# Norm, router and scatter of the first expert layer moved from their own stage into the attention loop

## The chip, the cores and the metric

One core of a Trainium2 chip runs one program. Its engines are TensorE (PE; PEld is its weight load), VectorE (DVE), ScalarE (ACT), GpSimd (POOL) and SyncE (SP), each with an in-order queue of its own. The metric is the device time in microseconds of one execution; three runs of the kernel before gave 1678.68 to 1683.46, with a median of 1678.73.

## The reference

Four residual layers work on x, 2 sequences of 2048 tokens with 128 features. The change touches the end of the first and the start of the second.

```python
x = x + attn_a(layernorm(x))   # 16 heads of 64, rotary, a window of 128 tokens before each block
x = x + ffn(layernorm(x))      # 8 experts, the best two of each token
x = x + attn_b(layernorm(x))   # one head of 128, full attention over a sequence
x = x + ffn(layernorm(x))      # the same experts again

def ffn(x):                                       # token by token
    probs = softmax(x @ w_router)                 # 8 numbers
    topk_w, topk_idx = top_k(probs, 2)
    return sum(topk_w * (gelu(x @ w1[e] + b1[e]) @ w2[e] + b2[e]) for e in topk_idx)
```

## The kernel before

The kernel is written by hand, engine by engine; engines meet by semaphores that count, and stages are blocks, at whose ends all engines meet. Tokens are held in 32 tiles of 128, four tiles make a superblock, 8 superblocks in all.

**The attention stage** (`window_stage`) loops over the superblocks with one hardware loop per engine (`Fori(0, NSB)`); its body is written out for the 8 chunks c (two heads each) of a superblock and the 4 slots b (one tile each) of a chunk. Chunk c of superblock sb is unit u = 8 sb + c, so there are 64 units. The order in each queue is the order in the body. TensorE in slot b: scores of three slots ahead (L507), transposes of the probabilities of the next slot (L517), then one of the projections for two units ahead in slots 0 to 2 (L477, L495) or, in slot 3, the transposed sums (`turn_sums`, L538, which wait for POOL's spread rb) and the output projection (L547), and the values (L530). DVE: the masked maxima of the scores (L666), in slot 0 the normalisation of the unit before, in slots 1 and 2 the rotary halves (`swap_halves` L675, `times_cos` L679) and the kept values (L685), in slot 2 the inverted sums. ACT: exponentials (L598), copies of the transposes (L606), and the projections' biases (L612, L618) or the sums' copy (L628). POOL, once per unit (`unit`): copies of the last keys and values (L809, L812), the rotary product and sum of Q (L787, L794), the spread of the inverted sums (L802), product and sum of K. POOL also adds the output bias and takes the next superblock's x at chunk 6 (L779, L774), and makes a low half of x at chunk 3 (L766). SP meanwhile writes zeros into both buffers `xg` of the two expert layers (L753), to one semaphore. At chunk 1 of the next superblock DVE adds the attention output into x (`add_out`, L705); for the last superblock it does so behind the loop.

**The seam** is one small block (POOL writes the token numbers into `xw`, L1409) and then `norm_stage` with `router=True`. SP fetches the expert weights `w1` and `w2` at its start (L196). For each superblock: DVE takes statistics (L212 to L223), ACT the root (L347), DVE normalises into `xw` (L228, L233), TensorE transposes it (L385), ACT copies that (L353) and the rows once more for the second choice (L354), TensorE makes the logits (L393), DVE subtracts their maximum (L242, L243), ACT takes exponentials (L344), DVE makes probabilities, order and one-hot choices (L250 to L268), adds them up by tile (L270), TensorE counts the tokens ahead of each (L374, L376), DVE turns that into a slot per token (L278 to L284), and POOL scatters the tile's rows into `xg` with one indirect DMA per tile and choice:

```python
for t in range(TILES):
    ...
    for r in range(TOPK):
        nc.gpsimd.indirect_dma_start(
            out=rows, out_offset=bass.IndirectOffsetOnAxis(ap=s.slot[:, r, t:t + 1], axis=0),
            in_=s.xw[:, r, t, :], in_offset=None).then_inc(put, 16)
pool.wait_ge(put, 16 * TILES * TOPK)
```

That is L422, 64 times. DVE, two superblocks ahead at most, then makes the table of blocks (`groups`, L289 to L311), ACT casts the first expert weights (L361) and DVE subtracts the cast (L331).

**The first expert stage** fetches blocks of 256 rows from `xg` (SP, L897); its first matmul waits for the first of them. The second expert layer uses `norm_stage` and `expert_stage` again, much later.

Of the kernel before, what the change touches and what calls it, by code (L numbers as in the profile page):

```python
# [13 lines left out]
P = 128  # L14
# [129 lines left out]
def norm_stage(nc, sems, tag, s, first=False, router=False, collect=False):  # L144
# [7 lines left out]
    with ExitStack() as ctx:  # L152
# [251 lines left out]
        if first or router:  # L404
            @block.gpsimd
            def _(pool):
# [8 lines left out]
                pool.wait_ge(s.s_zeroed, 16 * 2 * ZERO_DMAS)  # L415
# [13 lines left out]
def window_stage(nc, sems, s):  # L429
# [8 lines left out]
    with ExitStack() as ctx:  # L438
# [24 lines left out]
        def units(sb, c):  # L463

            u = CHUNKS * sb + c
            return u, u + 2, (c + 2) % CHUNKS, (sb if c + 2 < CHUNKS else sb + 1)

# [5 lines left out]
        def _(pe):  # L473
# [93 lines left out]
            with pe.Fori(0, NSB) as sb:  # L567
                for c in range(CHUNKS):
                    u, v, vc, vsb = units(sb, c)
                    for b in range(SB_TILES):  # L570
                        G = SB_TILES * u + b
                        if b == 0:
                            scores(c, 3, u, G + 3)
                        else:
                            scores((c + 1) % CHUNKS, b - 1, u + 1, G + 3)
                        transposes((b + 1) % SB_TILES, G + 1)
# [13 lines left out]
                        values(c, b, u, G)  # L590
            project_out(CHUNKS * NSB - 1, CHUNKS - 1, NSB - 1)

        @block.scalar
        def _(act):
# [43 lines left out]
            with act.Fori(0, NSB) as sb:  # L638
                for c in range(CHUNKS):
                    u, v, vc, vsb = units(sb, c)  # L640
                    for b in range(SB_TILES):
                        G = SB_TILES * u + b
                        probabilities((c + (b + 2) // SB_TILES) % CHUNKS, (b + 2) % SB_TILES, G + 2)
                        read_pt((b + 1) % SB_TILES, G + 1)
                        if b == 0:
                            read_q(v, vc)
                        if b == 1:
                            read_k(v, vc)
                        if b == 2 and c == 2:
                            act.wait_ge(S["k_ps"], START + CHUNKS * sb)  # L650
                            high_x(sb + 1)
                        if b == 3:
                            read_sums(u)

        @block.vector
        def _(dve):
# [50 lines left out]
            dve.wait_ge(s.s_rope, 64)  # L707
            ch.link(nc.vector.memset(rT[:, :], 0.0))
# [11 lines left out]
            with dve.Fori(0, NSB) as sb:  # L720
                ch.enter(start, sb, 1)
                for c in range(CHUNKS):
                    u, v, vc, vsb = units(sb, c)
                    for b in range(SB_TILES):
# [14 lines left out]
                        if b == 2:  # L739
                            swap_halves(v, 1, "k_sb")  # L740
                            keep_v(v, vc)
                            times_cos(vsb, 1)
            normalise(CHUNKS * NSB - 1, CHUNKS - 1)
# [3 lines left out]
        def _(sp):  # L747

            sp.wait_ge(s.s_zero, 1)
            for xg in s.xg:  # L750
                part = xg.rearrange("(n j) (r p) d -> n p (j r) d", n=ZERO_DMAS, p=P)
                for n in range(ZERO_DMAS):
                    sp.dma_start(part[n], s.zeros[:, :].unsqueeze(1).to_broadcast(  # L753
                        [P, XBLOCKS // ZERO_DMAS * GROUP // P, ROW])).then_inc(s.s_zeroed, 16)
            sp.wait_ge(s.s_zeroed, 16 * 2 * ZERO_DMAS)

        @block.gpsimd
        def _(pool):
# [60 lines left out]
            for v in range(2):  # L819
                unit(v, v, 0)  # L820
            start = ch.base + ch.n
            with pool.Fori(0, NSB) as sb:
                ch.enter(start, sb, 2 * CHUNKS)
                for c in range(CHUNKS):
                    u, v, vc, vsb = units(sb, c)
                    if vc == 0:
                        add_bias(sb)
                        pool.wait_ge(S["v_ps"], START + CHUNKS * (sb + 1))
                        take_x(sb + 1)
                    if c == 3:  # L830
                        low_x(sb + 1)
                    unit(v, vc, vsb, spreads=True)

# [453 lines left out]
def bass_hybrid(nc, hidden, wq, wk, wv, wo, bq, bk, bv, bo, wb, w_router, w1, b1, w2, b2, cos, sin, out):  # L1287
    with ExitStack() as ctx:
# [36 lines left out]
        s.s_zero, s.s_zeroed, s.s_count, s.s_mask = (m.sem(n) for n in ("s_zero", "s_zeroed", "s_count", "s_mask"))  # L1325

        with ExitStack() as actx:
# [16 lines left out]
            with nc.Block() as block:  # L1344
# [28 lines left out]
                def _(pool):  # L1373
# [10 lines left out]
                    nc.gpsimd.tensor_copy(s.groupno[:, :], number[:, :])  # L1384

# [11 lines left out]
            window_stage(nc, m, s)  # L1397
# [13 lines left out]
        norm_stage(nc, m, 1, s, router=True)  # L1411
# [72 lines left out]
```

## Time and profile before

| | |
|---|---|
| median of three runs | 1678.73 us |
| the profiled execution | 1680.55 us, span of its instructions 1678.8 us |
| busy over the span | PE 77%, PEld 60%, DVE 60%, ACT 55%, POOL 46% |
| attention units (after the head, before the last write) | about 92 to 820 us |
| seam: last attention write to the first expert matmul | 820.2 to 931.9 us |
| first expert blocks | from 931.9 us |
| mean granted TensorE clock | 0.88 of 2.4 GHz |

The span begins with the first instruction; the rest of an execution's time lies around it. Times in rows are microseconds from there unless a column says ns. In a timeline a row is start, duration, engine, line, operation, what it writes and reads, and in brackets the engine's idle time before it and what ended it.

### The profile page before, as it was taken

The page shows a single profiled execution, that of the slowest core. Times are in us where ns is not written, and L with a number is a line of the kernel's source. Part 1 is how long each engine was busy: PE and PEld are TensorE (multiplying, and loading weights), DVE is VectorE, ACT ScalarE, POOL GpSimd, SP SyncE. Part 2 cuts the span into 40 slices and gives each one's busy share as a digit, 9 for nine tenths or more (in the row PEclk, how much of TensorE's full clock was granted, in tenths as well). Part 3 has the DMA queues.
Part 4 walks back from the last instruction along what each step waited for, and adds up shares of the span by engine and source line. Part 5 has one row for each costly group of instructions (what it writes and reads, how often), then busy time and mean ns, then how long its engine had stood idle before and what let it go on. Part 6 is the DMA issues. An engine that isn't in the chain of part 4 may idle for free. (4 is left out here: it accounts for less than half of the span.)

```text
span 1678.8 us, 35216 instructions
## 1 busy us (share of the span) xinstructions
PE 1300.5 (77%) x9684; PEld 1014.9 (60%) x9684; DVE 1008.7 (60%) x3721; ACT 918.3 (55%) x2325; POOL 777.6 (46%) x797
## 2 busy tenths in 40 slices
PE   0699899999999999999641788925988954187891
PEld 0466666666666666666431688912775844177891
DVE  5565566666666656666684445646885877344553
ACT  1377677777776777777541444513765854044450
POOL 4356566666666666656377244510000007634451
PEclk9799999999999999999855898967999975589896
DMA  5799990000000000000311121130000001121115
GB/s 182 135 208 201 207 204 16 0 1 0 1 0 0 1 0 1 0 1 0 101 51 51 53 65 49 62 103 1 1 2 1 0 2 53 48 60 58 57 56 150
DMA packets 129331, 91.55 MB, mean 55 GB/s; under 512 B 9083, under 2 KB 121998, under 8 KB 128960
## 3 DMA queue, kind: packets, MB, share of 16 engines
q1 hardware_dynamic: 118848, 71.32, 20.1%
q0 software_dynamic: 9216, 16.94, 2.9%
q10 hardware_dynamic: 1152, 2.13, 0.4%
q14 instruction: 88, 0.72, 0.1%
q8 instruction: 27, 0.44, 0.1%
HBM read 30.86 MB, written 61.57 MB: 55 GB/s over the span
## 5 line engine op out<-in xcount | busy, mean ns | idle before, releaser
L666 DVE CUSTOM_DVE_ANT_0 sc<-ps,mask 128x256 f32<-128x256 f32 x518 | 199.3, 422 | 280.7 <-PE ps L507 279.6
L787 POOL TENSOR_TENSOR rot<-rot,sin 128x512 f32<-128x512 f32 x132 | 184.4, 1397 | 249.8 <-DVE rot L675 249.8
L598 ACT ACTIVATE sc<-sc,mx 128x256 f32<-128x256 f32 x516 | 256.9, 501 | 20.0 <-DVE mx L666 11.7
L422 POOL DMA_INDIRECT xg<-xw,slot x128 | 123.9, 968 | 287.1 <-DVE slot L284 251.7
L919 POOL DMA_INDIRECT yt<-yo,xt x160 | 160.3, 1002 | 204.8 <-DVE yo L1019 175.6
L606 ACT COPY pT<-pt 128x512 f32<-128x512 f32 x257 | 150.6, 586 | 149.4 <-PE pt L517 138.4
L507 PE MATMUL ps<-K,Q 64*128 64x256 f32 x1036 | 185.5, 434 | 1.7 <-DVE mx L666 1.7
L979 ACT ACTIVATE hT<-ph,b 128x256 f32<-128x256 f32 x320 | 125.7, 477 | 87.7 <-PE ph L942 87.7
L517 PE MATMUL pt<-ident,sc 128*128 128x128 f32 x1028 | 169.8, 288 | 0.0
L530 PE MATMUL po<-pT,V 128*64 128x128 f32 x2048 | 169.3, 286 | 0.0
L960 PE MATMUL py<-w2s,hT 128*128 128x128 f32 x1280 | 162.2, 282 | 1.4 <-ACT hT L979 1.4
L517 PEld LDWEIGHTS pt<-ident,sc 128*128 128x128 f32 x1028 | 108.5, 141 | 86.2 <-issue 77.9
L960 PEld LDWEIGHTS py<-w2s,hT 128*128 128x128 f32 x1280 | 156.6, 199 | 2.2 <-ACT hT L979 2.2
L942 PE MATMUL ph<-xh,w1s 128*128 128x256 f32 x640 | 145.8, 310 | 0.0
L530 PEld LDWEIGHTS po<-pT,V 128*64 128x64 f32 x2048 | 107.2, 136 | 63.3 <-issue 26.3
L974 ACT CAST xh<-px 128x256 fp32r<-128x256 f32 x80 | 29.9, 374 | 155.1 <-PE px L933 113.3
L942 PEld LDWEIGHTS ph<-xh,w1s 128*128 128x128 f32 x640 | 114.2, 207 | 0.0
L933 PE MATMUL px<-ident,xt 128*128 128x128 f32 x160 | 34.1, 298 | 102.6 <-DMA xt<-xg 67.1
L507 PEld LDWEIGHTS ps<-K,Q 64*128 64x128 f32 x1036 | 79.8, 187 | 47.7 <-issue 44.0
L1001 DVE CAST w1s<-w1h 128x512 fp32r x80 | 33.8, 422 | 119.3 <-issue 118.6
L598 ACT ACTIVATION_READ_ACCUMULATOR sc<-sc,mx 128x1 f32 x516 | 98.6, 191 | 0.0
L675 DVE STREAM_SHUFFLE rot<-lin 128x512 f32<-128x512 f32 x132 | 97.5, 739 | 0.1
(185 smaller groups left out, 2846.3 us busy)
## 6 DMA issues: line engine op xcount, KB each, us to landing
xg<-zeros SPq DMA_DIRECT2D x76, 520.0 KB, 10.0
xt<-xg SPq DMA_DIRECT2D x80, 130.0 KB, 2.1
got<-yt SPq DMA_DIRECT2D x32, 256.0 KB, 5.0
yt<-yo,xt POOLq DMA_INDIRECT x160, 2.2
x<-in_hidden SPq DMA_DIRECT2D x8, 256.0 KB, 8.3
w<-in_w SPq DMA_DIRECT2D x1, 2048.0 KB, 9.7
xg<-xw,slot POOLq DMA_INDIRECT x128, 2.3
out_x<-x SPq DMA_DIRECT2D x8, 256.0 KB, 4.2
```

Of the source, the lines that this page charges most:

```text
L422: nc.gpsimd.indirect_dma_start(out=rows, out_offset=bass.IndirectOffsetOnAxis(ap=s.slot[:, r, t:t + 1], axis=0), in_=s.xw[:, r, t, :], in_ ...
L507: ins = nc.tensor.matmul(ps[:, h, 0:2 * P], Q[r, c % QBUF, b * P:(b + 1) * P], K[r, c, b * P:(b + 2) * P], start=True, stop=True)
L517: ins = nc.tensor.transpose(pt[:, b % 2, h, kb, :], sc[:, b, h, kb * P:(kb + 1) * P], s.ident[:, :])
L530: ins = nc.tensor.matmul(po[h * HD:(h + 1) * HD, c % 2, b * P:(b + 1) * P], V[:, c, b + kb, h, :], pT[:, b % 2, h, kb, :], start=(kb == 0) ...
L598: nc.scalar.activation(sc[:, b, h, :], sc[:, b, h, :], ACT.Exp, scale=-1.0, bias=mx[:, b, h:h + 1], accum_out=ls[:, c % 2, b, h:h + 1]).th ...
L606: nc.scalar.copy(pT[:, b % 2, :, :, :], pt[:, b % 2, :, :, :]).then_inc(S["pt"], 1)
L666: nc.vector.tensor_tensor_reduce(sc[:, b, h, :], ps[:, h, 0:2 * P], (mask0 if b == 0 else mask)[:, :], -float(HD) ** -0.5, 3e38, ALU.add, ...
L787: nc.gpsimd.tensor_tensor(rot[:, which, :], rot[:, which, :], s.sin[:, pos(sb)], ALU.mult).then_inc(S["pool"], 1)
L919: nc.gpsimd.indirect_dma_start(out=s.yt, out_offset=bass.IndirectOffsetOnAxis(ap=xt[:, k, r, HID:HID + 1].bitcast(U32), axis=0), in_=yo[:, ...
L942: ins = nc.tensor.matmul(ph[:, k % 2, i, :], w[a], x[:, k % 2, :], start=(n == 0), stop=(n == 2))
L960: ins = nc.tensor.matmul(py[:, k % 2, r * P:(r + 1) * P], hT[:, k % 2, i, r * P:(r + 1) * P], w2s[:, k % 2, i, :], start=(i == 0), stop=(i ...
L979: nc.scalar.activation(hT[:, k % 2, i, :], ph[:, k % 2, i, :], ACT.Gelu_apprx_tanh, bias=s.b1[:, bass.ds(e * HCHUNKS + i, 1)]).then_inc(S[ ...
```

## The change

The norm, routing and scatter of a superblock (class `Router`, with buffers for one superblock) are issued inside the attention loop while the next superblock is worked on; the last superblock's are issued in a new stage behind it (`tail_stage`), which takes the place of `norm_stage` for the first expert layer and also holds the weight fetch, the block table and the casts. The first superblock's turn of the attention body is written out ahead of the loop, which then has seven turns. Numbers in brackets are (chunk, slot). The second choice's copy of the rows goes from ACT to POOL; bias and low half of x move to chunks 2 and 5, the high half on ACT from chunk 2 to chunk 4; the two buffers' zeroing gets a semaphore each; the token numbers are written in the preamble.

```diff
+        ROOT, TURN, LOGITS, EXPS, COUNT = (2, 2), (3, 2), (4, 0), (4, 1), (6, 0)
+        few = ps[:, 0, 2 * P:2 * P + SB_TILES * EXPERTS]
...
-            with pe.Fori(0, NSB) as sb:
+            def turn(sb, routed):
...
+                        if routed and (c, b) in (LOGITS, COUNT):
+                            for h in range(2):
+                                pe.wait_ge(S["max"], START + 2 * G + 5 + h)
+                            if (c, b) == LOGITS:
+                                rt.logits(pe, sb - 1, few)
+                            else:
+                                rt.count(pe, sb - 1, few)
                         if b == 0:
                             scores(c, 3, u, G + 3)
...
+                        if routed and (c, b) == TURN:
+                            pe.wait_ge(S["pt"], START + G + 1)
+                            rt.turn(pe, sb - 1, whole(pt[:, b % 2, :, :, :]))
+                        if routed and (c, b - 1) == TURN:
+                            pe.wait_ge(rt.S["xs"], START + sb)
                         transposes((b + 1) % SB_TILES, G + 1)
...
+            turn(0, False)
+            with pe.Fori(0, NSB - 1) as i:
+                turn(i + 1, True)
...
                         probabilities((c + (b + 2) // SB_TILES) % CHUNKS, (b + 2) % SB_TILES, G + 2)
+                        if routed and (c, b) == TURN:
+                            rt.read(act, sb - 1, whole(pt[:, b % 2, :, :, :]))
                         read_pt((b + 1) % SB_TILES, G + 1)
+                        if routed and (c, b) == ROOT:
+                            rt.root(act, sb - 1)
+                        if routed and (c, b) == EXPS:
+                            rt.exponentials(act, sb - 1)
...
+                        if routed and (c, b) in (LOGITS, COUNT):
+                            dve.wait_ge(S["s"], START + G + 4)
+                            stand_alone(dve, s)
+                        if routed and (c, b) == LOGITS:
+                            rt.shift(dve, sb - 1, few)
+                        if routed and (c, b) == COUNT:
+                            rt.assign(dve, sb - 1, few)
                         maxima(c, (b + 3) % SB_TILES, G + 3)
...
+                        if routed and (c, b) == (1, 3):
+                            dve.wait_ge(S["res"], START + sb + 1)
+                            stand_alone(dve, s)
+                            rt.statistics(dve, sb - 1)
+                        if routed and (c, b) == (3, 0):
+                            rt.normalise(dve, sb - 1)
+                        if routed and (c, b) == (4, 3):
+                            rt.order(dve, sb - 1)
+                        if routed and (c, b) == (5, 0):
+                            rt.choose(dve, sb - 1)
+                        if routed and (c, b) == (5, 3):
+                            rt.accumulate(dve, sb - 1)
+                        if routed and (c, b) == COUNT:
+                            rt.slots(dve, sb - 1)
...
+            rt.nothing(pool)
...
+                    if c == 2:
+                        add_bias(sb)
                     if vc == 0:
-                        add_bias(sb)
                         pool.wait_ge(S["v_ps"], START + CHUNKS * (sb + 1))
                         take_x(sb + 1)
-                    if c == 3:
+                    if c == 5:
                         low_x(sb + 1)
                     unit(v, vc, vsb, spreads=True)
+                    if routed and c == 3:
+                        rt.second(pool, sb - 1)
+                    if routed and c == 6:
+                        pool.wait_ge(s.s_zeroed, 16 * ZERO_DMAS)
+                        rt.scatter(pool, sb - 1, (0, 1))
+                    if routed and c == 7:
+                        rt.scatter(pool, sb - 1, (2, 3))
```

`scatter` issues one indirect DMA for each tile of its list and each of the two choices, so four per call above and eight in `tail_stage`; `nothing` issues one whose rows all lie out of bounds. `normalise` waits until the scatters of the superblock before have landed, since they read the same `xw`:

```diff
+    def normalise(self, dve, g):
+        dve.wait_ge(self.S["std"], START + g + 1)
+        stand_alone(dve, self.s)
+        self.link(self.nc.vector.reciprocal(self.rstd[:, :], self.tmp[:, 0, :]))
+        dve.wait_ge(self.put, 16 + 16 * TOPK * SB_TILES * g)
...
+    def scatter(self, pool, g, tiles):
...
+        pool.wait_ge(self.S["xc"], START + g + 1)
...
+        pool.wait_ge(self.S["slot"], START + g + 1)
...
+        @block.gpsimd
+        def _(pool):
+            rt.second(pool, g)
+            rt.scatter(pool, g, range(SB_TILES))
+            pool.wait_ge(rt.put, 16 + 16 * TOPK * TILES)
```

## Rows read from the trace of the kernel before

**Rows 1.** Busy by stretch: us, then PE, PEld, DVE, ACT, POOL, clock, DMA.

```profile
92.00:820.30 728.30, 704.46 (x5700) 493.94 (x5698) 447.79 (x1597) 522.52 (x1459) 456.71 (x468) 1.00 0.26 46
```

**Rows 2.** Timeline, end of the attention stage on POOL and DVE.

```profile
816.74 1.27 POOL L794 TENSOR_TENSOR K<-lin,rot 128x512 f32<-128x512 f32 x1 [0.20 <-POOL rot L787]
...
819.55 0.69 DVE L705 TENSOR_TENSOR x<-x,pout 128x512 f32<-128x512 f32 x1 [1.25 <-PE pout L547]
```

**Rows 3.** Instructions of L422, 820 to 935: ns min/median/max, first and last start.

```profile
L422 POOL DMA_INDIRECT xg<-xw,slot x64: 957/962/1314, 840.2 to 920.6; - x64
```

**Rows 4.** Timeline, the first superblock in the norm stage.

```profile
821.30 1.00 DVE L212 BATCH_NORM_STATS2 stats<-x 128x6 f32<-128x128 f32 x4
...
823.35 0.21 ACT L347 ACTIVATE tmp<-tmp 128x4 f32<-128x4 f32 x1 [0.94 <-DVE tmp L223]
...
825.02 0.17 DVE L228 RECIPROCAL rstd<-tmp 128x4 f32<-128x4 f32 x1
...
826.48 1.09 PE L385 MATMUL tp<-ident,xw 128*128 128x128 f32 x4 [6.97 <-DVE xw L233]
...
830.61 0.23 ACT L344 ACTIVATE ex<-sh 128x32 f32<-128x32 f32 x1 [0.60 <-DVE sh L243]
...
833.52 0.18 DVE L250 TENSOR_REDUCE red<-ex 128x4 f32<-128x32 f32 x1
...
834.58 0.09 DVE L258 MATCH_VALUE_LOAD ti<-top,pr 128x8 f32 x1
...
836.17 0.77 DVE L270 TENSOR_TENSOR acc<-acc,both 128x8 f32<-128x8 f32 x4
...
839.07 0.17 DVE L284 CAST slot<-slotf 128x8 uint32<-128x8 f32 x1
```

**Rows 5.** The tile w, its two late fetches: issue to landing.

```profile
DMA to landing us min/median/max: 9.7/13.3/16.8
```

**Rows 6.** Timeline of DVE, end of the norm stage.

```profile
898.45 0.16 DVE L289 TENSOR_SCALAR fewi<-cnt 128x8 int32<-128x8 f32 x1
...
902.36 5.08 DVE L331 TENSOR_TENSOR w<-w,w1h 128x512 fp32r<-128x512 f32 x8
```

**Rows 7.** Timeline, waits inside attention units.

```profile
629.38 1.51 POOL L787 TENSOR_TENSOR rot<-rot,sin 128x512 f32<-128x512 f32 x1 [3.92 <-DVE rot L675]
...
807.12 0.42 DVE L666 CUSTOM_DVE_ANT_0 sc<-ps,mask 128x256 f32<-128x256 f32 x1 [2.87 <-PE ps L507]
...
807.52 0.59 ACT L606 COPY pT<-pt 128x512 f32<-128x512 f32 x1 [1.20 <-PE pt L517]
...
809.63 0.42 DVE L666 CUSTOM_DVE_ANT_0 sc<-ps,mask 128x256 f32<-128x256 f32 x1 [0.93 <-PE ps L507]
...
815.43 0.65 PE L538 MATMUL pj<-ident,rb 128*128 128x128 f32 x4 [0.29 <-POOL rb L802]
```

**Rows 8.** Timeline, eight weight loads of the value projection in the loop.

```profile
800.80 0.97 PEld L495 LDWEIGHTS pj<-wv,xs 128*128 128x128 f32 x8
```

**Rows 9.** Timeline of ACT, from the exponential to the next root.

```profile
830.86 1.28 ACT L347 ACT_TABLE_LOAD   x1
832.41 0.21 ACT L347 ACTIVATE tmp<-tmp 128x4 f32<-128x4 f32 x1 [0.27 <-DVE tmp L223]
```

**Rows 10.** Timeline of ACT, the sums' copies of three units that follow each other.

```profile
161.40 0.59 ACT L628 COPY rT<-pj 128x512 f32<-128x512 f32 x1 [0.36 <-PE pj L538]
...
172.76 0.59 ACT L628 COPY rT<-pj 128x512 f32<-128x512 f32 x1 [0.36 <-PE pj L538]
...
190.63 0.59 ACT L628 COPY rT<-pj 128x512 f32<-128x512 f32 x1
```

**Rows 11.** Tile xg: the zeroing, ns min/median/max, first and last start.

```profile
L753 SPq DMA_DIRECT2D xg<-zeros x76: 398/2492/3536, 56.9 to 248.7; - x76
```

**Rows 12.** Instructions of L802 and of tile yt, ns min/median/max.

```profile
L802 POOL COPY rb<-rs x64: 606/1077/1092, 91.2 to 814.2; 128x512 f32<-128x512 f32 x64
...
L919 POOL DMA_INDIRECT yt<-yo,xt x160: 977/980/1292, 947.4 to 1646.4; - x160
```

More of the change, by code:

```diff
@@ L413, in _ @@
                     return
-                pool.wait_ge(s.s_zeroed, 16 * 2 * ZERO_DMAS)
+                pool.wait_ge(s.s_zeroed2, 16 * ZERO_DMAS)
                 rows = s.xg[tag // 2].rearrange("j p d -> (j p) d")
@@ L637, in _, with turn @@
             read_pt(0, 0, first=True)
-            with act.Fori(0, NSB) as sb:
+            def turn(sb, routed):
                 for c in range(CHUNKS):
@@ L648, in _ @@
                             read_k(v, vc)
-                        if b == 2 and c == 2:
+                        if b == 2 and c == 4:
                             act.wait_ge(S["k_ps"], START + CHUNKS * sb)
@@ L653, in _ @@
                             read_sums(u)
+            turn(0, False)
+            with act.Fori(0, NSB - 1) as i:
+                turn(i + 1, True)
         @block.vector
@@ L719, in _, with turn @@
             start = ch.base + ch.n
-            with dve.Fori(0, NSB) as sb:
+            def turn(sb, routed):
                 ch.enter(start, sb, 1)
+                if routed:
+                    rt.begin(dve, sb - 1)
                 for c in range(CHUNKS):
@@ L742, in _ @@
                             times_cos(vsb, 1)
+                        if routed and (c, b) == (1, 3):
[12 more added lines that the diff above has]
+                            rt.slots(dve, sb - 1)
+            turn(0, False)
+            with dve.Fori(0, NSB - 1) as i:
+                turn(i + 1, True)
             normalise(CHUNKS * NSB - 1, CHUNKS - 1)
@@ L749, in _ @@
             sp.wait_ge(s.s_zero, 1)
-            for xg in s.xg:
+            for xg, done in zip(s.xg, (s.s_zeroed, s.s_zeroed2)):
                 part = xg.rearrange("(n j) (r p) d -> n p (j r) d", n=ZERO_DMAS, p=P)
@@ L820, in _, with turn @@
                 unit(v, v, 0)
+            rt.nothing(pool)
             start = ch.base + ch.n
-            with pool.Fori(0, NSB) as sb:
+            def turn(sb, routed):
                 ch.enter(start, sb, 2 * CHUNKS)
@@ L1324, in bass_hybrid @@
         s.n_small = len(small)
[L1325 removed]
+        s.s_zero, s.s_zeroed, s.s_zeroed2, s.s_count, s.s_mask = (
+            m.sem(n) for n in ("s_zero", "s_zeroed", "s_zeroed2", "s_count", "s_mask"))
+        rt = Router(nc, m, s, 1)
         with ExitStack() as actx:
@@ L1384, in _ @@
                     nc.gpsimd.tensor_copy(s.groupno[:, :], number[:, :])
+                    for k in range(TOPK):
+                        nc.gpsimd.iota(rt.ids[:, k, :].bitcast(I32), pattern=[[P, TILES]], base=k * TILES * P,
+                                       channel_multiplier=1)
                 @block.vector
```

232 lines of the change are left out of this document (227 added, 5 removed).

## The prediction

> **What bounds the kernel now.** I read the busy time by stage first, then the seam between the attention stage and the first expert stage, then who waits for whom inside one attention unit.
>
> In the attention loop TensorE works 704 of 728 us [rows 1]: what is added to its queue, or makes it wait, is paid in full. A unit (one chunk of one superblock, 64 in all) has four slots b = 0 to 3. The last write of the attention stage ends at 819.55 + 0.69 = 820.24, and POOL's last product before it at 816.74 + 1.27 = 818.01 [rows 2]. What follows is bound elsewhere: 64 scatters run one after another on POOL from 840.2 to 920.6 + 0.96 = 921.6, one per 1.28 us ((920.6 - 840.2) / 63) [rows 3]. From 820.24 to 921.6 are 101.3 us in which TensorE has almost nothing to do, and the first expert block waits for the last scatter. The change moves seven eighths of this under the attention loop, so two things have to be priced: how short the seam becomes, and what the busy loop pays.
>
> **The seam.** POOL issues four scatters in chunk 6 and four in chunk 7, and those of the last chunk stand behind POOL's last product: 818.01 + 4 x 1.28 = 823.1, 2.9 behind 820.24. The stage cannot end before. One change of block falls away with the preset of the token numbers; the present 1.06 from 820.24 to 821.30 [rows 2, 4] holds two, so I take 0.5. Then the last superblock goes alone through the chain that its first one goes through now [rows 4]: statistics and root 821.30 to 823.56 (2.26), reciprocal to exponential 825.02 to 830.84 (5.82), probabilities to slots 833.52 to 839.24 (5.72), 13.8 together; the gaps that I leave out hold other superblocks' work. Two added copies and more hand-overs: 0.5. From the slots to the first scatter 1.0 (839.24 to 840.2), then seven pitches and one scatter, 9.9 [rows 3, 4]. Sum 2.9 + 0.5 + 14.3 + 1.0 + 9.9 = 28.6, against 101.3: **72.7 us saved**. What is late next is close behind. The expert weights are still fetched by SP at the start of that block and land 16.8 us after their issue [rows 5], at 3.4 + 16.8 = 20.2; eight casts on ACT and eight subtractions on DVE follow pair by pair, 5.08 for the subtractions [rows 6] and one cast ahead of them, so about 26. DVE's own order, 17.7 to the slots, then the block table and the subtractions (898.45 to 907.44, 9.0 [rows 6]), gives 26.7. Both end before the scatters, which also have to land; the margin is some 2 us. What follows (landing, first fetch, first block) is the same code as before.
>
> **The attention loop pays.** Each part with what covers it; seven superblocks are routed in the loop.
>
> POOL. It idles 3.92 us per unit before the first product, and the spread that it makes later in the unit is what TensorE waits for (0.29) [rows 7]: a delay beyond 3.92 goes straight to TensorE. Four scatters are 5.1, so the next unit is late by 1.2. This happens after every chunk 6 (7 times) and every chunk 7 but the last (6 times): 13 x 1.2 = **15.6 us**. The copy of the rows in chunk 3 (0.6 to 1.1 by the copies of that size [rows 12]), the bias in chunk 2 and the low part in chunk 5 are one operation each, inside the 3.92: nothing. With the cover gone each would cost its own length. The landing of a scatter is waited for only three chunks later. The new waits on POOL (rows zeroed, copy, slots) are long met, since the slots come in slot 0 of chunk 6 and POOL asks at its end; behind them stand the next unit's products. SP's queue is not passed: its 76 zeroing transfers, the first buffer's 38 ahead, are issued by 248.7 [rows 11], and the first scatter comes at about 265 (seven units behind 184).
>
> TensorE. Eight weight loads for the logits, 0.97 by the value projection of the same count [rows 8], with 0.17 for the new waits: 1.14. The counting, four loads: 0.5 + 0.2. The four transposes (about 0.4 by the same row) go in front of the place where TensorE waits for POOL anyway, so most of it is covered.
>
> DVE. After the maxima, slot 3 leaves 2.87 idle, slot 0 leaves 0.93 [rows 7]. Statistics (821.30 to 823.35, 2.05), order (833.52 to 834.58, 1.06) and accumulation (0.77) [rows 4] stand in slots 3: nothing. In slots 0: normalisation 825.02 to 826.48, 1.46, is 0.5 too long; the choice 834.58 to 836.17 with one more copy, 1.8, is 0.8 too long; assignment and slots, six operations of about 0.2 (the last is 0.17), are 0.3 too long [rows 4]. The lateness reaches the next shuffle, then POOL's product and its spread, then TensorE: 0.5 + 0.8 + 0.3. The shift fits.
>
> ACT. A root inside the loop needs another table, and the exponentials need theirs back. The row shows 1.28 for a load, with the next activation starting 0.27 after it, when its input came [rows 9]: 1.28 + 0.21 + 1.28 = 2.8 in chunk 2. ACT idles (728.3 - 522.5) / 64 = 3.2 per unit [rows 1], 1.20 of it in one piece in the slot after next [rows 7], and the root stands behind the slot's copy, with the exponentials one slot ahead of TensorE: nothing. The Trainium skill, "ScalarE: Activation LUTs", section "What ACT_TABLE_LOAD costs", puts a switch at about 2.66 us, its drain included. By that the root would hold ACT for 5.5 us, some 1.6 beyond the cover, and the sum would be 11 us worse; the trace does not show that drain between exponential, load and root.
>
> Per routed superblock without POOL's delays: 0.5 + 1.14 + 0.8 + 0.7 + 0.3 = 3.44; times 7 is 24.1. With POOL's: **39.7 us**. Bounds: 13 when everything but logits and counting is hidden (1.84 x 7), about 70 when hand-overs double (third rival).
>
> **The first return of the loop.** Consecutive units are 11.36 apart (161.40 to 172.76), but over the first return to the top it is 17.87 [rows 10], 6.5 more, while the zeroing runs (to 248.7 [rows 11]). After the change the first superblock is written out, the loop is entered without a return, and its first return comes about 100 us later, behind the zeroing: **6.5 us saved**. It could stay if a first return always costs this; then 0.
>
> **The sum.** -72.7 + 39.7 - 6.5 = -39.5. The profiled execution took 1680.55 (span 1678.8); its median of three is 1678.73, so 1639 in those terms.
>
> **Rivals.**
>
> *The loop hides nearly all of it.* When the spread no longer runs beside DVE's product it takes 0.61 in place of 1.08 [rows 12], and DVE's slots have more room than the row I took (its chunk holds a mask copy as well). Then only logits and counting are paid: -72.7 + 13 - 6.5 = -66, 1612. Against it: 5.1 against 3.92 is arithmetic. Chance 0.12.
>
> *Hand-overs double the stalls.* If the 1.0 from the slots to the first scatter is paid ahead of each group of four, POOL's delay is 2.2 and costs 28.6; if each dependent small operation on DVE costs twice, 1.6 becomes 3.2 per superblock, 11 more; and the first return keeps its 6.5. Then -72.7 + 28.6 + 35.3 = -8.8, 1670. Against it: in the seam the scatters pass satisfied waits without a longer pitch. Chance 0.10.
>
> *Slower: scatters wait for DVE.* POOL's copy takes 0.606 alone and 1.077 beside a DVE operation with two inputs [rows 12], so POOL can be made to wait. If each of the 52 scatters that delay a unit waited out the 0.69 of such an operation [rows 2] and that 0.47, 1.16 in all, the price would be 52 x 1.16 = 60, the sum +21, 1699. It decides from 0.76 per scatter, a pitch of 2.0. Against it: 160 scatters beside a busy DVE in the expert stage last 0.977 to 1.292 us, hardly more than the 0.957 to 1.314 in the seam [rows 3, 12]. The Trainium skill, "SBUF — State Buffer", section "SBUF: two separate sides", has a rule that speaks for this rival: DVE operations that take both ports keep POOL from writing the descriptors of its DMAs. By the figures in that page's section "A bandwidth-pool intuition that's wrong (but worth ruling out)", 620 ns alone and about 3100 beside a copy, the price would be some 130 us (an estimate); the trace does not agree. Chance 0.08.
>
> That the seam does not shrink is no case: the last group has eight scatters.
>
> **How the numbers follow.** Forecast 0.70, its own range 1624 to 1656 (POOL's delay 0.6 to 1.8, DVE's half to one and a half, the return's 6.5 or not). Hidden 0.12, doubled 0.10, slower 0.08. The range 1618 to 1668 leaves out the slower case and parts of the first two rivals. About 0.3%, 5 us, is what a measurement tells from no change: faster takes the forecast, the first rival and over half of the second, 0.88; within it 0.04; slower 0.08.
>
> **What would show it.** Right: 8 scatters behind the last attention write, ending about 28 us after it; units of about 12.5 in chunks 7 and 0 and 11.4 to 12.5 in 3 to 6; the wait of TensorE for the spread longer in chunks 7 and 0; no unit of 17.9. Wrong: a scatter pitch near 2 in the loop, TensorE waiting for probabilities behind the root, or a seam that ends with the weights and not with the last scatter.

## The result, and the profile after

The changed kernel takes 1652.62 us (median of 4 runs, 1649.71 to 1654.18) against 1680.6 for the kernel before on the same chip: ratio 0.983, 95% interval 0.981 to 0.985. That is 28 us gained; 39.5 were forecast. The profiled execution took 1654.07 (span 1652.3; before 1680.55 and 1678.8), 26.5 less. Up to TensorE's first sums it is 0.7 shorter; from the first sums to the last 46.8 longer (723.0 to 769.8); from the end of the last attention write to the first expert matmul 68.8 shorter (111.7 to 42.9); the unchanged rest 3.8 shorter. So the seam gave nearly what was expected, and the loop took more.

**The loop.** First the busy time by stretch (us; PE, PEld, DVE, ACT, POOL, granted clock, DMA), the attention stage and then the 6 us behind the count in four superblocks:

```profile
91.72:866.33 774.61, 729.79 (x5810) 515.27 (x5810) 534.66 (x1945) 546.50 (x1494) 509.80 (x528) 0.99 0.25 49
244.00:250.00 6.00, 4.75 (x34) 3.29 (x34) 2.83 (x14) 2.63 (x7) 1.17 (x4) 1.00 1.11 210
343.00:349.00 6.00, 5.67 (x32) 3.90 (x32) 2.39 (x13) 2.25 (x6) 0.25 (x2) 0.72 0.00 1
442.00:448.00 6.00, 5.68 (x32) 3.91 (x32) 2.39 (x13) 2.25 (x6) 0.24 (x2) 0.72 0.01 1
541.00:547.00 6.00, 5.78 (x32) 4.03 (x33) 2.48 (x12) 2.25 (x6) 0.15 (x1) 0.72 0.00 1
```

TensorE's busy time grew by 25 against [rows 1], the stage by 46: the other half is waiting (busy time includes what matmuls take longer at a lower clock). Where, the transposed sums tell, one group per unit. The timeline of TensorE, the sums of chunks 6 and 7 of superblock 3 and of chunks 0 to 6 of superblock 4 (a distance counts for the chunk at its end):

```profile
453.66 0.65 PE L815 MATMUL pj<-ident,rb 128*128 128x128 f32 x4 [0.28 <-POOL rb L1134]
465.63 0.65 PE L815 MATMUL pj<-ident,rb 128*128 128x128 f32 x4 [0.92 <-POOL rb L1134]
477.65 0.65 PE L815 MATMUL pj<-ident,rb 128*128 128x128 f32 x4 [0.67 <-POOL rb L1134]
489.00 0.65 PE L815 MATMUL pj<-ident,rb 128*128 128x128 f32 x4 [0.28 <-POOL rb L1134]
500.95 0.65 PE L815 MATMUL pj<-ident,rb 128*128 128x128 f32 x4 [0.28 <-POOL rb L1134]
512.65 0.65 PE L815 MATMUL pj<-ident,rb 128*128 128x128 f32 x4 [0.21 <-POOL rb L1134]
524.99 0.65 PE L815 MATMUL pj<-ident,rb 128*128 128x128 f32 x4 [0.29 <-POOL rb L1134]
537.55 0.65 PE L815 MATMUL pj<-ident,rb 128*128 128x128 f32 x4 [0.97 <-POOL rb L1134]
552.54 0.65 PE L815 MATMUL pj<-ident,rb 128*128 128x128 f32 x4 [0.28 <-POOL rb L1134]
```

Against 11.36 [rows 10] the distances are 11.97 and 12.02 (chunks 7 and 0: +0.6, +0.66), 11.35 (1), 11.95 (2: +0.59), 11.70 (3: +0.34), 12.34 (4: +0.98), 12.56 (5: +1.2) and **14.99 (6: +3.6)**. The other routed superblocks repeat this within 0.08, but for superblock 1, whose chunk 0 has no scatters ahead of it (11.35) and whose chunk 6 takes 14.07. The unit of 17.87 is gone, and the units of superblock 0, written out ahead of the loop, take 11.20 to 11.24; no run shows why.

**Chunk 6.** POOL, DVE's accumulating adds and TensorE's count in the timeline:

```profile
537.38 1.27 POOL L1119 TENSOR_TENSOR rot<-rot,sin 128x512 f32<-128x512 f32 x1
537.56 1.11 DVE L556 TENSOR_TENSOR r_acc<-r_acc,r_both 128x8 f32<-128x8 f32 x1
538.82 1.32 DVE L556 TENSOR_TENSOR r_acc<-r_acc,r_both 128x8 f32<-128x8 f32 x2 [0.15 <-DVE r_acc L556]
538.85 1.27 POOL L1126 TENSOR_TENSOR K<-lin,rot 128x512 f32<-128x512 f32 x1 [0.20 <-POOL rot L1119]
540.08 0.60 POOL L1106 COPY xs<-xT 128x512 f32 x1
540.67 0.26 DVE L556 TENSOR_TENSOR r_acc<-r_acc,r_both 128x8 f32<-128x8 f32 x1 [0.52 <-DVE r_acc L556]
541.22 0.38 PE L561 MATMUL ps<-r_both,before 128*128 128x32 f32 x2 [1.54 <-DVEq L557]
```

Four adds of 8 columns last from 537.56 to 540.93, 3.37 us; the same line takes 1.11 behind the loop, 0.77 before [rows 4]. The first ends at 538.67, just behind POOL's product (538.65). Of the next pair the first falls between two operations of POOL and takes 0.17; the second takes 1.02 and ends at 540.14, just behind POOL's next product (540.12). The fourth starts only as POOL's copy ends (540.67 and 540.68). TensorE stands at the count for 1.54, and the 6 us behind it have a granted clock of 0.72 of 2.4 GHz, so a part of them at 1.2; so in six superblocks of the seven, only in superblock 1 it stays at 1.00. Chunk 2 has the same picture (DVE's statistics, POOL's product and its add of the bias):

```profile
490.31 1.28 POOL L1126 TENSOR_TENSOR K<-lin,rot 128x512 f32<-128x512 f32 x1 [0.20 <-POOL rot L1119]
490.60 1.01 DVE L474 TENSOR_SCALAR r_mean<-r_tmp 128x4 f32<-128x4 f32 x1
491.55 1.27 POOL L1111 TENSOR_TENSOR x<-x,bo 128x512 f32 x1
491.82 1.02 DVE L476 SCALAR_TENSOR_TENSOR r_tmp<-r_tmp 128x4 f32<-128x4 f32 x1
```

Four columns take 1.0, and both operations end 0.02 behind POOL's (491.61 and 491.59, 492.84 and 492.82); the statistics last 4.2, not 2.05 [rows 4].

**Chunk 3.** Here DVE normalises and TensorE has the four transposes of the normalised rows. TensorE's timeline:

```profile
508.65 0.66 PE L498 MATMUL pt<-ident,r_xw 128*128 128x128 f32 x4
509.15 0.60 PE L794 MATMUL pt<-ident,sc 128*128 128x128 f32 x4
```

Up to 508.65, 7.7 us into the unit, TensorE keeps the pace of chunk 1, which has nothing added. The transposes put it 0.5 behind (509.15 - 508.65), and 0.34 of that is left at the end of the unit. So chunk 3 pays for the transposes; nothing that the normalisation holds up shows on TensorE.

**The seam**, in the timeline:

```profile
865.64 0.69 DVE L1008 TENSOR_TENSOR x<-x,pout 128x512 f32<-128x512 f32 x1 [1.25 <-PE pout L824]
...
868.11 0.96 POOL L605 DMA_INDIRECT xg<-r_xw,r_slot  x1 [0.31 <-issue]
874.06 0.29 POOL L1759 IOTA xw<- 128x32 int32 x2 [5.00 <-DVEq L1754]
874.68 0.87 DVE L468 BATCH_NORM_STATS2 r_stats<-x 128x6 f32<-128x128 f32 x4 [8.35 <-PEq L1754]
...
891.52 0.17 DVE L580 CAST r_slot<-r_slotf 128x8 uint32<-128x8 f32 x1
...
895.39 4.89 DVE L673 TENSOR_TENSOR w<-w,w1h 128x512 fp32r<-128x512 f32 x8
...
902.70 0.97 POOL L605 DMA_INDIRECT xg<-r_xw,r_slot  x1 [0.30 <-issue]
909.23 0.69 PE L1278 MATMUL px<-ident,xt 128*128 128x128 f32 x2 [18.69 <-DMA xt<-xg]
```

From the last write (866.33) to the last scatter's end (903.67) are 37.3 us, 28.6 forecast: 2.7 to the end of the loop's last scatter, 5.6 to the statistics, 17.0 to the slots, 0.8, and 11.2 for eight scatters. The 5.6 hold POOL's drain at the block's end, which its sequencer shows until 873.80, 4.73 behind that scatter. Lines L709 (the attention block's end) and L612 (the end of the new stage, behind eight scatters), in ns and us:

```profile
L709 POOLq DRAIN  x1: 8758/8758/8758, 865.0 to 865.0; - x1
L612 POOLq DRAIN  x1: 707/707/707, 905.2 to 905.2; - x1
```

The loop's scatters themselves (ns min/median/max) are as short as those of [rows 3]:

```profile
L605 POOL DMA_INDIRECT xg<-r_xw,r_slot x56: 954/958/1037, 258.4 to 868.1; - x56
```

and the root's two table loads on ACT cost TensorE nothing (they lie at the end of chunk 2, which takes 11.36 once the statistics are not held up, below, and at the start of chunk 3, where TensorE is not late):

```profile
498.62 1.28 ACT L481 ACT_TABLE_LOAD   x1
...
500.13 1.28 ACT L891 ACT_TABLE_LOAD   x1
```

### The profile page after: what moved, and what is told of

Its sections match the earlier page's. It is cut to its first block and busy times, and to the rows that moved or that the text cites. A ratio compares the mean times of both kernels' runs of the same rounds, so it can differ in the third digit from the quotient of the medians.

```text
span 1652.3 us, 35398 instructions
## 1 busy us (share of the span) xinstructions
PE 1296.9 (78%) x9684; PEld 1011.8 (61%) x9684; DVE 1046.4 (63%) x3737; ACT 915.1 (55%) x2319; POOL 782.1 (47%) x808
## 5 line engine op out<-in xcount | busy, mean ns | idle before, releaser
L1119 POOL TENSOR_TENSOR rot<-rot,sin 128x512 f32<-128x512 f32 x132 | 179.6, 1360 | 234.8 <-DVE rot L978 234.8
L784 PE MATMUL ps<-K,Q 64*128 64x256 f32 x1036 | 189.7, 433 | 3.7 <-DVE mx L969 2.8
L422 POOL DMA_INDIRECT xg<-xw,slot x64 | 62.1, 970 | 243.1 <-DVE slot L284 225.4
L784 PEld LDWEIGHTS ps<-K,Q 64*128 64x128 f32 x1036 | 83.6, 186 | 50.1 <-issue 38.6
L982 DVE TENSOR_TENSOR lin<-lin,cos 128x512 f32<-128x512 f32 x132 | 110.2, 835 | 0.0
```

The source lines that it names most:

```text
L784: ins = nc.tensor.matmul(ps[:, h, 0:2 * P], Q[r, c % QBUF, b * P:(b + 1) * P], K[r, c, b * P:(b + 2) * P], start=True, stop=True)
L982: nc.vector.tensor_tensor(lin[:, which, :], lin[:, which, :], s.cos[:, pos(sb)], ALU.mult).then_inc(S["q_cos" if which == 0 else "k_cos"], 1)
L1119: nc.gpsimd.tensor_tensor(rot[:, which, :], rot[:, which, :], s.sin[:, pos(sb)], ALU.mult).then_inc(S["pool"], 1)
```

## The experiments

Theory 1: a small DVE operation that reads or writes SBUF in one of the forms seen above waits until POOL's running operation ends; the chains in slots 3 meet POOL's two-input products. Theory 2, the rival: the longer chains and their hand-overs cost that time wherever they stand in the loop. The kernel before gave medians from 1685.6 to 1693.9 beside these runs, so times are compared as ratios to it (the changed kernel: 0.983), and units within one profile.

**The count later.**

```diff
-ROOT, TURN, LOGITS, EXPS, COUNT = (2, 2), (3, 2), (4, 0), (4, 1), (6, 0)
+ROOT, TURN, LOGITS, EXPS, COUNT = (2, 2), (3, 2), (4, 0), (4, 1), (6, 3)
```

> TensorE's count moved three slots later, from (6,0) to (6,3); everything else as in the changed kernel. Both theories: the four accumulating adds still take 3.4 us in the loop, but TensorE no longer waits 1.5 to 1.8 us for them in the middle of a unit, so the unit of chunk 6 falls from 15.0 us (14.1 in superblock 1) to about 11.4 to 11.8, the granted clock of that unit stays at 1.00, and the kernel gains about 3.2 x 7 = 22 us on the changed kernel: about 1630. If instead the shortage is DVE's own time in that unit, the wait only moves to the assignment and the unit stays near 14.

1644.44, ratio 0.975 (0.971 to 0.979). The adds still take 3.38, TensorE does not wait at the count, the clock behind it stays at 1.00 and chunk 6 takes 11.67. But only 10 us were gained from first to last sums, not 22: chunk 7 rose from 12.03 to 13.1 in every superblock, and four of six chunks 0 by 0.9 to 1.9. POOL now waits for the later slots ahead of its scatters, TensorE waits 1.76 to 1.87 for POOL's spread at the end of chunk 7, and behind that wait its clock fell to 0.72 in three superblocks, whose next chunk 0 takes 12.9 (the fourth, 13.92, is the loop's first return). Timeline, and the 6 us behind the wait (columns as above), in superblock 4:

```profile
550.46 1.03 POOL L605 DMA_INDIRECT xg<-r_xw,r_slot  x1 [1.67 <-DVE r_slot L580]
559.44 0.97 PE L815 MATMUL pj<-ident,rb 128*128 128x128 f32 x4 [1.76 <-POOL rb L1134]
559.40:565.40 6.00, 5.96 (x39) 4.67 (x39) 1.30 (x5) 2.40 (x7) 5.03 (x5) 0.72 0.08 26
```

So the later count took the wait from TensorE's queue and put one into POOL's, and in three superblocks the clock's loss came with it.

**The adds a slot later.** In addition:

```diff
-                        if routed and (c, b) == (5, 3):
+                        if routed and (c, b) == (6, 0):
                             rt.accumulate(dve, sb - 1)
```

> As the count at (6,3), and the four accumulating adds moved from behind DVE's slot (5,3) to behind (6,0), where GpSimd's rotation, weights and copies of the unit before are done. Theory 1 (each add waits until GpSimd's running operation with two inputs in SBUF ends): the four adds take about 1.1 us as in the seam, not 3.4. Theory 2 (the hand-overs stretch any chain of DVE that stands in the loop): still about 3.4 us. The time by theory 1 about 1630, as with the count alone or 1 us under it; by theory 2 the same as with the count alone.

1636.89 (2 runs), ratio 0.971 (0.966 to 0.976). The adds take 1.11 in all seven superblocks, with POOL's last copy of that stretch just done (timeline):

```profile
529.75 0.29 POOL L1144 COPY V<-V 128x128 f32<-128x128 f32 x1
530.80 0.16 DVE L556 TENSOR_TENSOR r_acc<-r_acc,r_both 128x8 f32<-128x8 f32 x1
531.12 0.17 DVE L556 TENSOR_TENSOR r_acc<-r_acc,r_both 128x8 f32<-128x8 f32 x1 [0.15 <-DVE r_acc L556]
531.44 0.48 DVE L556 TENSOR_TENSOR r_acc<-r_acc,r_both 128x8 f32<-128x8 f32 x2 [0.15 <-DVE r_acc L556]
```

Same operations, same hand-overs, inside the loop: theory 2 falls for the adds. 17.8 of the loop's 46.8 are now gone (752.0 from first to last sums). About 1630 was expected; chunk 7 still takes 12.57, with POOL waiting 0.86 for the slots ahead of its scatters.

**The bias two chunks later** (changed kernel otherwise).

```diff
-                    if c == 2:
+                    if c == 4:
                         add_bias(sb)
```

> The changed kernel with GpSimd's add of the bias moved from chunk 2 to chunk 4, nothing else. Theory 1: the unit of chunk 2 goes from 11.96 us to about 11.4 to 11.6, since the statistics' fifth operation (1.02 us, ending with that add) no longer waits; the one that waits for the weights' product (1.01 us) stays, so 0.3 to 0.5 us per superblock, 2 to 4 us in all: about 1649 to 1651; the unit of chunk 4 may rise by as much where DVE's order meets it. Theory 2 (chains stretched by hand-overs): the unit of chunk 2 stays at 11.9 to 12.0 and the time at 1652.

1650.21, ratio 0.980 (0.976 to 0.985): too close to 0.983 for the time to decide, but the units do. Chunk 2 takes 11.35 to 11.38 in all seven (11.95), and no other chunk rose but the one at the loop's first return (15.37): chunk 4, which now holds the add, takes 12.35 as before, so the add's own 1.27 on POOL was not the cost. The timeline has the one operation short and the other as before:

```profile
488.74 1.27 POOL L1126 TENSOR_TENSOR K<-lin,rot 128x512 f32<-128x512 f32 x1 [0.20 <-POOL rot L1119]
489.01 1.02 DVE L474 TENSOR_SCALAR r_mean<-r_tmp 128x4 f32<-128x4 f32 x1
...
490.24 0.23 DVE L476 SCALAR_TENSOR_TENSOR r_tmp<-r_tmp 128x4 f32<-128x4 f32 x1
```

Only a POOL operation was moved, and DVE's took 0.23 in place of 1.02: theory 1.

**The first superblock written out, nothing routed** (the kernel before; the same on ACT, DVE and POOL).

```diff
-            with pe.Fori(0, NSB) as sb:
+            def turn(sb):
...
+            turn(0)
+            with pe.Fori(0, NSB - 1) as i:
+                turn(i + 1)
```

> The kernel before with its first superblock written out ahead of the loop on every engine, as the changed kernel has it, and nothing of the router moved. If the written-out superblock is worth what the changed kernel's trace shows: no unit of 17.85 us at the loop's first return (6.5 us less) and units of 11.24 instead of 11.36 in superblock 0 (1 us less): about 1680.6 - 7.5 = 1673. If the 17.85 was tied to the transfers of that stretch and not to the loop's return, a unit of like length stays and the time is within 2 us of 1680.

1677.72, ratio 0.995 (0.993 to 0.997), 6 to 12 us under the kernel before; but from first to last sums its profile is only 0.7 shorter (722.3), and where the rest was gained is not shown. There is no unit of 17.87 behind superblock 0, yet one of 15.26 at the loop's new first return, one superblock later; chunk 2 and most chunks 0 take 11.7, for a reason that no run shows. In the unit of the first return DVE waits for nothing that the profile shows:

```profile
267.85 0.42 DVE L671 CUSTOM_DVE_ANT_0 sc<-ps,mask 128x256 f32<-128x256 f32 x1 [6.38 <-issue]
```

In the profiles of the other runs that unit takes 12.0 to 16.6 where the same unit a superblock later takes 11.4 to 13, in the changed kernel's 12.03: the first return costs 0 to 4.6 us at its new place. What differs, besides chip and kernel, is the zeroing. The 5 us from 265, in the changed kernel and in this run (columns as above; the last two are the share and GB/s of DMA):

```profile
265.00:270.00 5.00, 4.06 (x38) 3.03 (x38) 2.75 (x7) 1.80 (x6) 4.59 (x5) 1.00 0.01 3
265.00:270.00 5.00, 2.58 (x17) 1.52 (x16) 1.54 (x6) 3.24 (x10) 0.00 (x0) 0.91 0.94 165
```

In the changed kernel's profile SP issues the last zeroing at 247.6, and it has landed before the first return. In this run and in the ten others that return there the last one is issued at 263 to 278, so the transfers are still in flight, and that unit takes 0.2 to 4.6 more than its like a superblock later. Superblock 0 without a return, transfers in flight, has no long unit either (this run). So the long unit was seen only where a first return meets the transfers; no run moves the zeroing alone.

**No scatters in the loop.** The rows of superblocks 0 to 6 are left out of the experts' input (and the experts' output is zeroed ahead, so that it is defined).

```diff
-                        rt.scatter(pool, sb - 1, (0, 1))
-                    if routed and c == 7:
-                        rt.scatter(pool, sb - 1, (2, 3))
+                        pool.wait_ge(rt.S["slot"], START + sb)
```

> The changed kernel without the 56 scatters in the attention loop: the rows of superblocks 0 to 6 are not written to the experts' input, and the experts' output rows are zeroed by four more transfers on SyncE's queue behind the zeroing there (they run beside the second superblock or so); GpSimd still waits for the slots at the end of chunk 6. If GpSimd's own time is what the scatters cost there: the units of chunk 7 and of the next chunk 0 go from 12.03 us to 11.36, 9 us in all, and nothing stands behind the last sums any more, 2 to 3 us; the drain of GpSimd at the end of the attention block, which now ends at 873.80, falls to under 1 us, and the last superblock's block begins 4 to 5 us earlier after the last sums; together 15 to 17 us under the changed kernel, about 1636. If the wait for the slots costs it and not the scatters, chunk 7 stays at 12.0.

1639.57 (2 runs, 12.6 apart), ratio 0.971 (0.965 to 0.977), some 20 us under the changed kernel's 0.983 where 15 to 17 were expected. Chunks 7 and 0 take 11.35 to 11.41 but for the one at the first return: the scatters on POOL are their cost, 0.67 per group of four. Chunk 6 gained too, 4.3 us in seven superblocks, mostly since the clock behind the count fell in three of them and not in six; whether that comes of the scatters no run shows. Behind the loop the next block starts 0.3 after the last write, not 7.7:

```profile
850.02 0.69 DVE L1008 TENSOR_TENSOR x<-x,pout 128x512 f32<-128x512 f32 x1 [1.25 <-PE pout L824]
851.02 0.29 POOL L1762 IOTA xw<- 128x32 int32 x2 [2.54 <-DVEq L1757]
```

**Five places moved:** both edits of the count and the adds, the bias in chunk 4, and

```diff
-ROOT, TURN, LOGITS, EXPS, COUNT = (2, 2), (3, 2), (4, 0), (4, 1), (6, 3)
+ROOT, TURN, LOGITS, EXPS, COUNT = (2, 2), (3, 2), (3, 3), (4, 0), (6, 3)
...
                         if routed and (c, b) == (5, 0):
                             rt.choose(dve, sb - 1)
+                        if routed and (c, b) == (5, 3):
+                            rt.compare(dve, sb - 1)
```

> The changed kernel with five places moved: accumulating adds at (6,0), count at (6,3), add of the bias in chunk 4, logits at (3,3) with the exponentials at (4,0), and the choice cut in two, its indices and copies left at (5,0), its comparisons (four operations, three of them with two inputs in SBUF) at (5,3). Measured already: the first two bring the routed superblock to 5.4 us over 8 units of 11.36, the third takes 0.6 of it. Expected of the rest: at (5,0) 0.95 us instead of 1.97 stands ahead of the block's maxima, so chunk 5 goes from 12.56 to about 11.9; the shift stands in slot 3, where DVE waits for TensorE, so chunk 4 goes from 12.34 to about 11.7. Together about 3.6 us per superblock over 11.36, 1636.9 - 1.8 x 7 = about 1624. Theory 1 has a risk in it: the comparisons at (5,3) may each wait out GpSimd's product, up to 3 us, as the adds did there; chunk 5 then stays at 12.5 and chunk 6 rises over 11.8. Theory 2 (length of the chain alone) has no such risk and gives 1624.

1629.9, ratio 0.963 (0.960 to 0.965). Chunk 4 fell to 11.30 and chunk 5 to 11.46, but chunk 3 rose to 12.33 and chunk 6 to 12.43. Chunk 3 (+0.63) holds the logits now: they take TensorE 1.0 there, as in chunk 4 before, and its wait for POOL covers a part. In chunk 6 (+0.62 over the 11.80 with the adds at (6,0)) the comparisons stand beside POOL's products: one takes 1.26 in place of 0.19 and ends 0.03 behind POOL's. 4.0 per superblock are left over 11.36, 3.6 expected.

**Indices and copies at (4,3)** instead of (5,0).

> As the kernel with five places moved, and the indices and copies of the choice placed at (4,3), right behind the order, where DVE then waits 1.38 us for TensorE. 0.95 us fits into that wait: chunk 5 goes to about 11.4, 0.5 us per superblock under the version with them at (5,0), about 1620. If the order already ends too late there, chunk 5 stays at 11.9 and the time at 1624.

1632.0, ratio 0.964 (0.961 to 0.967). A miss: chunk 5 takes 11.92, against 11.46 with them at (5,0), as if the order had no room behind it. Left at (5,0).

**Scatters over three units.** In the first run three behind chunk 6, three behind 7, two behind the next 0; in the second behind 7, 0 and 1:

```diff
-                        rt.scatter(pool, sb - 1, (0, 1))
+                        rt.scatter(pool, sb - 1, [0, 1, 2])
...
+                    if routed and c == 0:
+                        rt.scatter(pool, sb - 2, [6, 7], wait=False)
```

> The version with five places moved, and the eight scatters of a superblock spread over three units instead of two: three behind chunk 6, three behind chunk 7, two behind the next superblock's chunk 0 (the first iteration's two, and only those, go to rows out of bounds). GpSimd idles 3.92 us per unit; four scatters take 5.1 us (pitch 1.27) and cost 0.66 a unit, three take 3.8 us. If GpSimd's time is the cost: chunk 0 goes from 12.02 to 11.36 to 11.5, chunk 7 from 12.58 by 0 to 0.6 (what remains is the assignment), chunk 1 stays at 11.36: 5 to 9 us under that version, 1621 to 1625. If each unit with a scatter pays for GpSimd's late start whatever their number, chunk 1 rises to about 12.0 and nothing is gained.

> The same with three scatters behind chunk 7, three behind the next chunk 0 and two behind chunk 1: GpSimd then waits for the slots a unit later. If the wait for the slots at the end of chunk 6 holds GpSimd (0.9 us in the version with the adds at (6,0)), chunk 7 falls to 12.0 or below, 0 to 4 us better than the other spread; the price is a unit of scatters more in the drain and ahead of the last superblock (five left over instead of two, 3 x 1.27 = 3.8 us). So 1621 to 1626, the same as the other spread within 2 us.

1628.84 and 1629.84, ratios 0.963 (0.959 to 0.967) and 0.965 (0.961 to 0.969): no gain at the end. In the loop there is one. In the first chunk 0 takes 11.36 to 11.41 and chunk 7 11.85; in the second all of 7, 0 and 1 take about 11.37, so what was left of chunk 7 was POOL's wait for the slots at the end of chunk 6. First to last sums: 744.3 with five places moved, 737.3 and 730.2. But the left-over scatters hold up the last superblock's normalisation, which writes into their rows. So, last:

**The last superblock with rows of its own.**

```diff
+        self.old = self.xw, self.slot
+        self.xw = m.sb("t_xw", [P, TOPK, SB_TILES, ROW])
+        self.slot = m.sb("t_slot", [P, TOPK, SB_TILES], U32)
...
-        dve.wait_ge(self.put, 16 + 16 * 5 + 16 * TOPK * SB_TILES * g)
+        if not hasattr(self, "old"):
+            dve.wait_ge(self.put, 16 + 16 * 5 + 16 * TOPK * SB_TILES * g)
```

> The version with scatters behind chunk 7, the next chunk 0 and chunk 1, and the last superblock's normalisation no longer waits for the five left-over scatters: behind the loop it writes to rows and slots of its own. In the version before, 27.8 us lie between the end of GpSimd's drain at the attention block's end and the last superblock's first scatter, against 18.4 in the version with two units of scatters; if that wait is the difference, the 14 us that the loop gained there (sums 730.6 us from first to last against 744.6) now reach the end: about 6 to 9 us under that version, 1621 to 1624. If the left-over scatters delay the chain in another way (GpSimd's copy of the rows stands behind them), 2 to 4 us at most.

> The version with five places moved once more, for a comparison on the same chip: 0.963 of the kernel before; the version with spread scatters should stand 0.004 to 0.006 below it if the left-over scatters' wait was what held it.

**1616.62**, ratio 0.956 (0.954 to 0.958), the fastest here, against 0.963 (0.961 to 0.966) of the version with five places moved on the same chip: 0.007 below it, where 0.004 to 0.006 were expected. From the block's start to the last superblock's first scatter are 18.3 us (832.50 to 850.78) instead of 27.8, with the five left-over scatters beside its chain:

```profile
832.50 0.29 POOL L1780 IOTA xw<- 128x32 int32 x2 [5.00 <-DVEq L1775]
...
850.78 0.99 POOL L617 DMA_INDIRECT xg<-t_xw,t_slot  x1 [10.18 <-DVE t_slot L584]
```

## Why the prediction was right, and where it was not

The direction, the mechanism and the range held; the gain was put 11.5 us too high. By its own steps:

- **"Statistics, order and accumulation stand in slots 3: nothing" is the step that failed.** The cover was idle time of DVE, and the durations came from a stage where POOL issues scatters. In the loop POOL's two-input products run in that slot. The adds took 3.37 in place of 0.77 and held TensorE at the count: chunk 6 paid 3.65, where 1.0 was forecast for counting and assignment. With the adds at (6,0) and the count at (6,3) chunks 6 and 7 pay 0.44 and, over the scatters' 0.67, 0.53: together the 1.0. The statistics took 4.2 for 2.05, 0.59 per superblock, shown by moving POOL's add. Together 3.2 per superblock over what was forecast, 23 us in seven, the clock's share included. The Trainium skill, "SBUF — State Buffer", section "SBUF: two separate sides", has the rule that the prediction used only for scatters: the port pair that DVE and GpSimd share is an exclusive lock, taken by a DVE operation with two SBUF inputs against a GpSimd operation that reads SBUF, and the other one blocks. The trace agrees for the adds (ends 0.02 behind POOL's). The one-input L474 waits as well (1.01); whether by the two-port modes that this section of the Trainium skill names too, no run here shows.
- **Part of chunk 6 is TensorE's clock.** With 0.72 behind the count the unit takes 15.0, with 1.00 it takes 14.07. The wait ahead of it was 1.54 or 1.55 in all seven superblocks, and the clock fell in six. No step had it.
- **POOL's delay** was mis-sized the other way: 0.67 per group, not 1.2; 13 groups cost 8.7, not 15.6. The place and cause were right; why half the size was enough is not shown.
- **Logits** held: 0.98 (1.14 forecast), and the shift was free. **Normalisation** was put at 0.5 and the four **transposes** at nothing, as mostly covered; chunk 3's 0.34 is the transposes', and the normalisation cost TensorE nothing that shows. Two terms were wrong here, and that they nearly cancel is luck. The **choice** cost 1.2, not 0.8: its chain took 1.97, and another 0.46 passes before the maxima start. The **root** was free: each load took 1.28, and the activation behind it started 0.01 to 0.02 later (499.91, 501.43). The prediction's sentence on a dearer switch has a slip, which its sum does not use: 5.5 against ACT's 3.2 of idle time is 2.3 too much, not 1.6.
- Added up: (0.59 + 0.34 + 0.98 + 1.2 + 3.65) x 7 + 8.7 = 56, less 6.5 for the first return, 1.0 for superblock 0's shorter units and 1 for superblock 1's clock, is 47.5; 46.8 were measured.
- **The first return**: 6.5 saved in this profile, as forecast, with the zeroing landed before it, as the prediction assumed. That it had landed by then was luck: in the eleven other profiles with their first return there it was still in flight, and the unit took 0.2 to 4.6 more.
- **The seam** took 37.3, not 28.6. The block change was put at 0.5 and took 5.6, since POOL's drain moved there; what it cost at the end of the norm stage is gone in return (10.3 from the last scatter to the first expert matmul before, 5.6 now), which the prediction had left out as unchanged code. The chain to the slots took 17.0 for 14.3, and eight scatters 11.2 for 9.9, two of them stretched to 1.50 beside DVE's subtractions. Net 68.8 saved, 72.7 forecast.
- **Rivals.** Scatters that wait for DVE: excluded in the loop (958 ns in the median, 1037 at most). Hand-overs doubled (the second rival; the bounds call it the third): POOL's delay was 0.67 per group and not its 2.2, and the adds at (6,0) take no longer than behind the loop. That the loop hides nearly all did not happen here; with other places for the same work the loop's bill fell from 46.8 to 7.2 (730.2 from first to last sums in the second spread), about what this rival gives for the loop (13 - 6.5).

## What to carry to other kernels

Idle time of an engine is cover for added work only if a neighbour that can hold it up is quiet there: before placing small VectorE operations in a gap, look at what GpSimd runs in that gap, not only at VectorE. Price a moved chain by a row in which the same neighbours run, or take the neighbour's operation (here 1.27 us) as the upper bound of each link; none here took longer. Look where in a unit the busiest engine falls behind, before a unit's extra time is put down to the work that was meant for it: in chunk 3 it was the transposes and not the normalisation. And when buffers are written in the loop by late transfers, ask who reuses them behind the loop: that wait can eat what the loop gained.

## What the runs showed of the hardware

- An operation of DVE on 4 or 8 columns, 0.16 to 0.23 us alone, took 1.01 to 1.11 where it met POOL's two-input operation of 128x512 (1.27), and ended 0.02 behind it; between two operations of POOL it took 0.15 to 0.17.
- POOL's drain at a block's end grew with the indirect DMAs issued since the last one. Begun about 1.5 us behind the last one, it took 0.71 us after 8, 0.87 after 10 and 1.12 after 13 (the new stage, by version), 5.29 after 64 (the norm stage) and 6.59 after 80 (an expert stage); in the changed kernel's attention block it ended 4.73 behind the last of 57. That is about 0.08 us for each (an estimate from these). Without the loop's scatters the attention block ends 0.3 behind its last write.
- TensorE's granted clock fell to 0.72 over the 6 us behind a wait of 1.55 in six superblocks of seven (five of seven in the run with the bias moved), behind 1.35 in three of seven (without the loop's scatters: chunk 6 took 14.8 there, 13.9 in the other four), and behind 1.76 to 1.87 in three of six chunks 0 (count later). Behind the later count itself, where it did not wait, the clock stayed at 1.00. The length of the wait alone does not decide it.
- A loop's first return can hold DVE for 4.2 to 7.7 us in which it waits for nothing that the profile shows: in ten of the eleven profiles in which the zeroing was still in flight then, and not in the one in which it had landed.
